# ACT empties the third product of a dense GNN stage, VectorE's short chains are woven, and neighbour scores are filled by scans

**Profiler page.** How to read it: one execution, slowest core, us unless ns; L and a number is a source line. 1 busy time by engine, 2 the same in 40 slices (tenths; PEclk the granted TensorE clock), 3 DMA queues, 4 the chain that set the end, 5 groups by cost and what they waited for, 6 DMA issues and landing times. The chain is left out here.

```text
span 7227.8 us, 96133 instructions
## 1 busy us (share of the span) xinstructions
PE 5041.7 (70%) x20944; PEld 3630.3 (50%) x20944; DVE 4928.0 (68%) x14135; ACT 2841.6 (39%) x7230; POOL 3519.6 (49%) x3081
## 2 busy tenths in 40 slices
PE   3188777777777747886677777777755554887565
PEld 1045666666666635554455544444433333665554
DVE  4177888888888866674799746666656666775554
ACT  0004666665666634443344434444432222442110
POOL 3702333333333348884888444434327663444776
PEclk8599888888898878888788889999976676998777
DMA  1003555555555544442677633434425554443343
GB/s 45 5 0 132 208 202 213 210 210 208 200 213 210 209 147 132 137 136 86 197 254 250 219 116 117 126 117 124 126 87 153 179 184 149 130 127 119 128 143 131
DMA packets 650994, 1098.38 MB, mean 152 GB/s; under 512 B 88604, under 2 KB 471312, under 8 KB 650567
## 3 DMA queue, kind: packets, MB, share of 16 engines
q1 hardware_dynamic: 525252, 838.20, 34.0%
q0 software_dynamic: 125440, 257.10, 12.5%
HBM read 525.89 MB, written 577.35 MB: 153 GB/s over the span
## 5 line engine op out<-in xcount | busy, mean ns | idle before, releaser
L897 PE MATMUL mm<-wl,tt 128*128 128x264 f32 x1568 | 517.8, 488 | 381.6 <-DVE f1o L1036 374.7
L853 POOL DMA_INDIRECT xd<-in_x_dram,index x196 | 201.8, 1030 | 1192.3 <-DMA XD<-xd 1160.9
L897 PE MATMUL mm<-w,tt 128*128 128x264 f32 x3136 | 751.9, 392 | 30.7 <-DVE hr L1036 12.8
L1343 POOL DMA_INDIRECT aim<-F,index x392 | 601.7, 1535 | 119.5 <-issue 119.5
L897 PEld LDWEIGHTS mm<-w,tt 128*128 128x128 f32 x3136 | 591.3, 195 | 135.0 <-issue 35.3
L897 PEld LDWEIGHTS mm<-wl,tt 128*128 128x128 f32 x1568 | 358.3, 240 | 487.8 <-issue 397.6
L1499 ACT ACTIVATE rows<-acc 128x260 f32<-128x260 f32 (+1 forms) x588 | 227.5, 387 | 876.2 <-PE acc L1490 616.7
L1343 POOL DMA_INDIRECT got<-F,index x392 | 491.7, 1254 | 125.8 <-issue 116.5
L1486 PE MATMUL acc<-got,sel 128*128 128x260 f32 (+1 forms) x1176 | 458.1, 479 | 98.4 <-DVE sel L1462 47.5
L862 POOL DMA_INDIRECT place<-PLACE,place_ix x392 | 440.9, 1125 | 105.9 <-issue 105.9
L689 PE MATMUL ps_deg<-hot_hi,hot_lo 128*128 128x392 f32 x784 | 280.4, 518 | 238.9 <-DVE hot_hi L673 177.6
(11 more groups left out here) (301 smaller groups left out, 13594.6 us busy)
## 6 DMA issues: line engine op xcount, KB each, us to landing
F<-f1o SPq DMA_DIRECT2D x97, 544.0 KB
F<-f2o SPq DMA_DIRECT2D x97, 528.0 KB, 4.6
HL<-ho SPq DMA_DIRECT2D x97, 528.0 KB, 2.7
xin<-in_x_dram SPq DMA_DIRECT2D x97, 512.0 KB, 5.5
H<-h SPq DMA_DIRECT2D x97, 512.0 KB, 3.4
X<-x3o SPq DMA_DIRECT2D x97, 512.0 KB
out_dram<-oo SPq DMA_DIRECT2D x97, 512.0 KB
drow<-DSTF SPq DMA_DIRECT2D x84, 448.0 KB
```

Of the source, the lines that this page charges most:

```text
L853: nc.gpsimd.indirect_dma_start(out=xd[:, n % 2, t, :], out_offset=None, in_=x, in_offset=bass.IndirectOffsetOnAxis(ap=index[:, tile, 1:2], ...
L897: last = nc.tensor.matmul(mm[PAIR[stage, q]][:, r, 0:F2W], lhs[:, q, 2 * r + k, :], w[:, k, :], start=(k == 0), stop=(k == KB - 1))
L1343: nc.gpsimd.indirect_dma_start(out=buf[:, n % SLOTS, t, :], out_offset=None, in_=table, in_offset=bass.IndirectOffsetOnAxis(ap=index[:, n ...
```

**Old kernel.**

| | before |
|---|---|
| median of the timed runs | 7224.14 us (7223.27 to 7239.16) |
| profiled execution | 7229.9 us |
| its span in the profile | 7227.8 us |
| granted TensorE clock, mean | 0.847 |
| busy: PE / DVE / ACT / POOL | 5041.7 / 4928.0 / 2841.6 / 3519.6 us |
| dense stage, 1640 to 2140 us: PE / DVE / ACT busy | 379.85 / 405.84 / 304.73 us of 500 |
| softmax pass, 5400 to 6020 us: PE / DVE / ACT / POOL busy | 346.74 / 400.35 / 148.04 / 418.62 us of 620 |

**Task.**

```python
h = relu(layernorm(x));  feat1 = h @ W1                  # layer 0, first attention
g = elu(feat1 + b1);     feat2 = g @ W2; x1 = x + feat2 + b2
h2 = relu(layernorm(x1))
h_raw = h2 @ W.T + b                                     # layer 2 (the "third product" here)
h_dir = h_raw / max(norm(h_raw), 1e-12)
h_mag = sigmoid(x @ mag_w.T + mag_b) * 1.5
h = h_dir * h_mag
scores = h[src] @ a_s + h[tgt] @ a_t                     # the two dots are columns 256, 257 of h
mx = maximum(segment_max(scores, tgt), -1e9)
ex = exp(scores - mx[tgt]); se = segment_sum(ex, tgt)
agg = segment_sum(h[src] * (ex / (se[tgt] + 1e-10))[:, None], tgt)
x = x1 + clip_norm(expmap0(h + agg))
```

**Modification.** PE adds the third product's bias by a bf16 product of ones with three bf16 parts of the bias row, and ACT copies that product out of PSUM (DVE did). On DVE the short chains become generators, stepped between large operations: the expmap scales between the statistics of x1, the layer norm and reciprocal root between the sums for x3o, the magnitudes before and between the evictions of f1. The order of DVE's unit changes with it: x3o and oo now stand in its second half, g near its front. In the third softmax pass nothing is gathered for the targets: the own scores of all edges are kept in SBUF by an earlier pass (`hl_score`, one product more in each group there), and `fill_scores` spreads them over each segment by scans and transposes before the groups begin.

```diff
-                        link(V.tensor_copy(b2_parts[at_, :], part[at_, :]))
+                    for row, parts, w in ((rb2, b2_parts, D), (rbl, bl_parts, F2W)):
+                        link(V.memset(parts[:, :], 0.0))
+                        link(V.tensor_copy(left[:, 0:w], row[:, 0:w]))
+                        for k in range(3):
+                            at_ = slice(32 * k, 32 * k + 1)
+                            link(V.tensor_copy(part[:, 0:w], left[:, 0:w]))
+                            link(V.tensor_tensor(left[:, 0:w], left[:, 0:w], part[:, 0:w], ALU.subtract))
+                            link(V.tensor_copy(parts[at_, :], part[at_, 0:w]))
...
@@ -896,6 +899,9 @@
                             for k in range(KB):
                                 last = nc.tensor.matmul(mm[PAIR[stage, q]][:, r, 0:F2W], lhs[:, q, 2 * r + k, :],
                                                         w[:, k, :], start=(k == 0), stop=(k == KB - 1))
+                                if bias is not None and k == 0:
+                                    nc.tensor.matmul(mm[PAIR[stage, q]][:, r, 0:F2W], ones3[:, :], bias[:, :],
+                                                     start=False, stop=False)
                         last.then_inc(sem, 1)
...
-                                multiply_half(at, "c", q, turns_before(at.back(1), "c"), tt[2], wl, s["mmc_h"])
+                                multiply_half(at, "c", q, turns_before(at.back(1), "c"), tt[2], wl, s["mmc_h"], bl_parts)
...
+                        if d.alive(U):
+                            hold(act, s["ho"], d.n - 1, pa)
+                            hold(act, s["x3"], d.n - 1, pa)
+                            for q in range(2):
+                                hold(act, s["mmc_h"], d.n * 2 + (q + 1), pa)
+                                nc.scalar.activation(hr[:, d.slot, 2 * q:2 * q + 2, :], mm[PAIR["c", q]][:, :, 0:F2W],
+                                                     ACT.Copy).then_inc(s["hr_h"], 1)
...
                             V.bn_stats(st[:, r, :], xin[:, a.slot4, r, :])
 
-                    def statistics(at):
+                    def squares(at):
 
                         d = at.back(4)
-                        take(layernorm_stats(nc, link, st, mean[:, :], dm[:, :], var[:, 0:2 * G]))
                         if d.alive(U):
                             hold(dve, s["sq"], d.n + 1, pv)
-                            link(V.tensor_scalar(var[:, 2 * G:3 * G], n2[:, d.slot, :], 1e-24, None, ALU.max))
+                            link.go(V.tensor_scalar(var[:, 2 * G:3 * G], n2[:, d.slot, :], 1e-24, None, ALU.max))
+
+                    def statistics(at):
+
+                        yield from layernorm_stats(nc, link, st, mean[:, :], dm[:, :], var[:, 0:2 * G])
                         hold(dve, s["h1_h"], min_int(at.n * 2, 2 * U), pv)
                         hold(dve, s["h2"], min_int(at.n - 3, U), pv)
-                        rsq = rt[:, at.slot, :]
-                        take(rsqrt(nc, link, rsq, var[:, :], ra[:, :], ROOT))
+                        yield from rsqrt(nc, link, rt[:, at.slot, :], var[:, :], ra[:, :], ROOT)
+
+                    def shifts(at):
+
                         if at.back(-1).alive(U) or at.back(2).alive(U):
-                            V.scalar_tensor_tensor(nm[:, at.slot, :], mean[:, :], -0.5, rsq[:, 0:2 * G],
+                            V.scalar_tensor_tensor(nm[:, at.slot, :], mean[:, :], -0.5, rt[:, at.slot, 0:2 * G],
                                                    ALU.mult, ALU.mult).then_inc(s["stats"], 1)
-                        if d.alive(U):
-                            hold(dve, s["ho"], d.n - 1, pv)
-                            take(magnitude(nc, link, fac[:, d.slot, :], em[:, d.slot, :], rsq[:, 2 * G:3 * G],
-                                           un[:, :], unc[:, :], n2[:, d.slot, :]))
-                            dve.sem_inc(s["unc"], 1)
+
+                    def norms(at):
+
+                        d = at.back(4)
+                        hold(dve, s["ho"], d.n - 1, pv)
+                        hold(dve, s["tanh"], d.n, pv)
+                        yield from magnitude(nc, link, fac[:, d.slot, :], em[:, d.slot, :], rt[:, at.slot, 2 * G:3 * G],
+                                             un[:, :], unc[:, :], n2[:, d.slot, :])
+
+                    def scales(e):
+
+                        hold(dve, s["tanh"], e.n + 1, pv)
+                        yield from expmap_scale(nc, link, ga[:, :], th[:, :], unc[:, :], gb[:, :], gc[:, :])
+                        n = link.go(V.tensor_tensor(ga[:, :], ga[:, :], fac[:, e.slot, :], ALU.mult))
+                        yield
+                        link.need(n)
 
                     x_stats(At(0, 0, 0, 4))
                     link.restart()
-                    statistics(At(-1, -1, 3, 4))
-
-                    def evacuate(at, stage, sem, out_rows, row, done):
-
-                        for q in range(2):
-                            half = slice(2 * q, 2 * q + 2)
-                            hold(dve, s[sem], at.n * 2 + (q + 1), pv)
-                            V.tensor_tensor(out_rows[:, half, :], mm[PAIR[stage, q]][:, :, 0:F2W], wide(row, F2W, 2),
-                                            ALU.add).then_inc(s[done], 1)
+                    take(statistics(At(-1, -1, 3, 4)))
+                    shifts(At(-1, -1, 3, 4))
+
+                    def evacuate(at, stage, sem, out_rows, row, done, q):
+
+                        half = slice(2 * q, 2 * q + 2)
+                        hold(dve, s[sem], at.n * 2 + (q + 1), pv)
+                        V.tensor_tensor(out_rows[:, half, :], mm[PAIR[stage, q]][:, :, 0:F2W], wide(row, F2W, 2),
+                                        ALU.add).then_inc(s[done], 1)
 
                     def unit(at):
                         a, z, b, c, d, e = (at.back(k) for k in range(6))
                         link.restart()
-                        if e.alive(U):
-                            hold(dve, s["tanh"], e.n + 1, pv)
-                            take(expmap_scale(nc, link, ga[:, :], th[:, :], unc[:, :], gb[:, :], gc[:, :]))
-                            link(V.tensor_tensor(ga[:, :], ga[:, :], fac[:, e.slot, :], ALU.mult))
-                            hold(dve, x3_out[e.slot], 16 * e.use, pv)
-                            for r in range(G):
-                                last = V.scalar_tensor_tensor(x3o[:, e.slot, r, :], hr[:, e.slot, r, 0:D], ga[:, r:r + 1],
-                                                              x1[:, e.slot4, r, :], ALU.mult, ALU.add)
-                            last.then_inc(s["x3"], 1)
-                        if d.alive(U):
-                            hold(dve, s["ho"], d.n - 1, pv)
-                            hold(dve, s["x3"], d.n - 1, pv)
-                            evacuate(d, "c", "mmc_h", hr[:, d.slot, :, :], rbl, "hr_h")
-                            hold(dve, s["hr_h"], d.n * 2 + 2, pv)
-                            V.tensor_scalar(em[:, d.slot, :], hr[:, d.slot, :, 258], -87.0, None, ALU.max)\
-                                .then_inc(s["em"], 1)
                         if at.back(-1).alive(U):
                             x_stats(at.back(-1))
-                        if e.alive(U):
-                            hold(dve, s["x3"], e.n + 1, pv)
-                            hold(dve, o_out[e.slot], 16 * e.use, pv)
-                            V.tensor_tensor(oo[:, e.slot, :, :], x3o[:, e.slot, :, :], wide(gcn_const, D, G),
-                                            ALU.add).then_inc(s["oo"], 1)
                         if z.alive(U):
                             hold(dve, s["exp"], z.n + 1, pv)
                             hold(dve, s["tp_h"], turns_before(at, "a"), pv)
                             V.scalar_tensor_tensor(g[:, :, :], zm[:, :, :], -1.0, f1o[:, z.slot, :, 0:D],
                                                    ALU.add, ALU.max).then_inc(s["g"], 1)
+                        if d.alive(U):
+                            hold(dve, s["hr_h"], d.n * 2 + 2, pv)
+                            V.tensor_scalar(em[:, d.slot, :], hr[:, d.slot, :, 258], -87.0, None, ALU.max)\
+                                .then_inc(s["em"], 1)
                         if b.alive(U):
                             hold(dve, f2_out[b.slot], 16 * b.use, pv)
-                            evacuate(b, "b", "mmb_h", f2o[:, b.slot, :, :], rb2, "f2_h")
+                            for q in range(2):
+                                evacuate(b, "b", "mmb_h", f2o[:, b.slot, :, :], rb2, "f2_h", q)
                             hold(dve, s["f2_h"], b.n * 2 + 2, pv)
                             hold(dve, s["h2"], b.n - 3, pv)
                             V.tensor_tensor(x1[:, b.slot4, :, :], xin[:, b.slot4, :, :], f2o[:, b.slot, :, 0:D],
                                             ALU.add).then_inc(s["x1"], 1)
+                        steps = scales(e) if e.alive(U) else iter(())
```

(134 more changed lines are left out.)

**Forecast.** The prediction took DVE's work plus its wait for ACT's exponential to bound the dense unit, and DVE and PE the softmax group: 7224 + 165 (dense stage) - 70 (pass) + 15 (extras) = 7334 us, range 7170 to 7430.

**After the run.** New time over old: 1.0044, so close to no change.

The changed kernel takes 7260.68 us (median of 9 runs, 7245.26 to 7270.3) against 7223.71 us of the kernel before on the same chip (10 runs): ratio 1.0044, 95% interval 1.0032 to 1.0056. It is slower by about 0.4%, 37 us. The forecast was slower by 110 us.

The account below looks back on a forecast made before the run.

Parts of the forecast that it names:

- The dense unit would go from 20.4 to 22.1 us, +165 us: Dense stage, 98 units: 14 us of DVE work from g to unc plus an 8.1 us wait, +165 us.
- DVE waits for ACT's exponential: Dense unit: DVE stands still from about 1.6 to 8.1 us after unc, until the exponential that g needs.
- Moving the third product to ACT gains about 1.5 us of DVE's work, PE has room for its bias products: Dense unit: two hr evictions of 0.7 us leave DVE; PE has room for four small bias products.
- Weaving gives back 1 to 2 us a unit: Dense unit: chains of 0.17 us operations run between large DVE operations, giving back 1 to 2 us.
- The softmax pass gives 70 us: Last softmax pass: seven of 14 gathers go, a group falls from 22 to near 19.5 us, -70 us over 28 groups.
- The extras cost 15 us: Filling the scores, splitting the bias and keeping the scores together add about 15 us.
- 7334 us, range 7170 to 7430, slower by 1.5%: Whole kernel: forecast time and range from 7224 us before; slower was given a chance of 0.65.

**Why the prediction had the direction and mechanism right and the size wrong.**

The main cause of the measured outcome is that two effects of the change nearly cancel. The dense stage became 185 us longer (20.1 to 22.0 us a unit) because DVE's new order, with `g` close behind the clipped norm `unc` that ACT's tanh waits for, leaves DVE nothing to do while ACT works from the tanh to the exponential that `g` needs. The third softmax pass became 160 us shorter (22.7 to 16.8 us a group) because half of its gathers are gone; the prediction had put that at 70 us. With only the pass changed the kernel took 7075 us (ratio 0.9758); with the whole change but DVE's old order in the dense stage 6978 us (0.9692); with the whole change 7261 us (1.0044).

- *The dense unit would go from 20.4 to 22.1 us, +165 us.* Right in mechanism and close in size: 22.0 us. The two terms were a wait of about 8.1 us from `unc` to `g` (7.9 in the trace after) and 14 us of DVE's work from `g` to the next `unc` (14.6), read in one unit of 22.5 us. The base was a little off: 20.1 us a unit over the whole stage, so the loss was 185 us.
- *DVE waits for ACT's exponential.* Right, but not the whole of it: a second wait was nearly level with it. DVE's rows after name the load of x instead, 6.2 us a unit. SyncE issues its transfers in order, and that load stood behind the stores of x3o and oo, which the new order also delays. I had not seen that wait. It cost next to nothing of its own: with the load issued early the wait moved to ACT's exponential and the unit fell by 0.2 us (ratio 0.9988). With ACT's two copies behind the exponential the load held DVE again (ratio 1.0000), and with both edits the unit fell by 0.3 us (0.9972), since ACT then waited for PE's transposes. What lengthens the unit is what these three kernels share, `g` right behind `unc` and the x statistics: with DVE's unit put back in its old order, unwoven, the time fell to 6978 us.
- *Moving the third product to ACT gains about 1.5 us of DVE's work, PE has room for its bias products.* Right in direction. With DVE's old order the move left 19.3 us a unit against 20.2 us without it, 85 us over the stage, but the two traces come from two chips; by the ratios (0.9692 against 0.9758) it is 48 us, 0.5 us a unit. So it gave 0.5 to 0.9 us of the 1.4 us that the evictions took. In the trace a further 0.6 us a unit went into DVE's waits ahead of `g` (60 us over the stage, 37 of them put down to ACT's exponential, against 5 without the move).
- *Weaving gives back 1 to 2 us a unit.* Right in size, and it didn't help. By the start times of one unit before, the work moved between `g` and `unc` is 5.9 us (scales 1.6, x3o 1.6, em 0.2, oo 1.1, f1 evictions 1.3) and not 5.1. From `g` to `unc` were 10.5 us before and are 14.6 after, so weaving gave 10.5 + 5.9 - 14.6 = 1.8 us. The steps did get cheap: chained operations start 0.20 us apart when nothing stands between them, and the statistics of x1 start 0.40 us apart with a step between them instead of 0.33 us. But weaving also moved `unc` behind the evictions, and that alone cost 51 us against the kernel with the old order (7029 against 6978 us), though it took 0.6 us off DVE's chain. On why small operations are dear, the Trainium skill's page "VectorE: DVE Perf Modes", section on the TRN2 errata, says that each Vector or Scalar instruction on SBUF pays a fixed extra cost, whose share is the smaller the larger the operand is; the trace after agrees in so far as a scalar_tensor_tensor on 12 elements a partition takes 0.17 us and one on 256 takes 0.48.
- *The softmax pass gives 70 us.* This is the step that failed: the term was mis-sized. In the traces the pass gave 160 us from its first to its last addition of scores and 8.6 us more ahead of the first; by the ratio with only the pass changed, 175 us. The prediction set a group near 19.5 us, bound by DVE and PE, without working it out. The windows before had the number: DVE was busy 400.35 of 620 us in the pass, 65%, which is 14.7 of a group's 22.7 us, PE was busy 12.7 us of it, and POOL's gathers, 1.4 us each with their gap, come to 9.8 us once seven are left. So a group could fall to 14.7 us by DVE's work, and it came near that, 16.8 us.

That DVE became the bound is read from a stretch of the pass after, and from POOL's row for the whole pass:

```profile
5850.00:6040.00 190.00, 129.87 (x509) 80.34 (x508) 174.30 (x544) 64.11 (x254) 81.82 (x77) 0.79 0.75 242
```
```profile
L1396 POOL DMA_INDIRECT got<-HL,index x190 | 203.4, 1071 | 239.5 <-PE acc L1543 189.1 <-issue 50.4
```

DVE is busy 174.30 of 190 us, 92%, with PE at 68%; over the whole pass it is busy 397.9 of 454 us, 88%. POOL, which had 19.6 us of gathers a group, now waits 189.1 us for PE to free buffers. No run made DVE faster there, so that it is the bound is read from its busy share.

- *The extras cost 15 us.* They cost nothing in sum. Ahead of the dense stage the trace after is 5.7 us longer, but in the five other kernels with the bias split the first `g` starts between 613.3 and 619.6 us (614.5 before), so splitting the bias costs 6 us at most. The 8.3 us right behind the stage come with DVE's new order: with the old order put back that stretch takes 84.6 us, and 85.1 before. Filling the scores hides wholly behind the first gathers. Of the 12.4 us that the stretch up to the third pass got shorter, 8.6 are the seven gathers that no longer stand ahead of its first addition. The stretch behind the pass got 4.2 us shorter, which is less than it differs between the traces of all kernels (1198.6 to 1212.3 us).
- *7334 us, range 7170 to 7430, slower by 1.5%.* Measured: 7260.68 us, slower by 0.4%. The sum 7224 + 165 - 70 + 15 with the two measured stage terms is 7224 + 185 - 160 - 3 = 7246 us by the traces. The direction was right and the wide range held the time, but the loss was 37 us and not 110. That the sign came out too was in part luck: the loss is the small rest of two large terms, and the pass term alone missed by 90 us, where the whole forecast loss was 110.

Before, a group of the pass took 22.7 us though POOL's gathers fill only 19.6. POOL's row for the pass before has most of the other 3.1 us:

```profile
L1343 POOL DMA_INDIRECT got<-HL,index x194 | 208.4, 1074 | 135.5 <-PE acc L1490 79.4 <-issue 56.1
```

POOL stood still 79.4 us, 2.9 us a group, for PE to free the buffers. Open is what made PE late. Rows before put 127.5 us of ACT's idle time in the pass, in stretches of up to 17.3 us, to a transfer that ACT doesn't wait for; they are gone after. What held ACT there wasn't tried.

**What to carry to other kernels.**

When two engines hand work to each other once a unit, find the pair of handovers and count what each has to do between them: moving operations from one side of a handover to the other changes the unit even if no engine gets more work (here by about 250 us in 7000, weaving included). Put the operation that starts the other engine's chain as early as it can stand, and fill the time until its answer with independent work; weaving chains lost time where it delayed that start (51 us here). For the stretch that loses its bound, divide the busy time of every other engine there by its groups before guessing the next bound. And look at the order in which one engine issues its transfers: here a load issued behind late stores came late itself.

**What the runs showed of the hardware that I had not expected.**

PE ran the third product at half rate behind its wait of about 4 us for the f1 eviction: two matmul records took 1.22 us right behind it and 0.61 us with no wait ahead.

```profile
1630.92 1.22 PE L900 MATMUL mm<-wl,tt 128*128 128x264 f32 x2 [3.95 <-DVE f1o L1065]
1631.93 0.43 PE L903 MATMUL mm<-bl_parts,ones 96*128 96x264 bf16 x1
...
1646.96 0.61 PE L900 MATMUL mm<-wl,tt 128*128 128x264 f32 x2
1647.41 0.28 PE L903 MATMUL mm<-bl_parts,ones 96*128 96x264 bf16 x1
```

The granted clock was 0.50 from 1630.9 to 1636 us, 1.2 GHz, and 1.00 from 1646.9 to 1649.1, 2.4 GHz. Behind each of the 11 such waits between 1500 and 1750 us (3.95 to 4.86 us) the first bias product took 0.42 or 0.43 us instead of 0.28. The kernel before shows the same behind most of its waits, as at 1702.45 us (3.86 us for a half product, behind 3.70 us of wait), but once not (2.02 us behind 3.71). The mean granted clock of the stretch from 1640 to 2140 us was 0.89 in the kernel before, 0.88 in the changed kernel and 0.93 with DVE's old order, where most of these waits are 2.0 to 2.4 us and the first two records behind them took 0.68 us. That the clock didn't set the unit of the changed kernel is read from PE's busy share there, 74%; no run tried it.

A bias product of ones with a row of bf16 parts, 96 by 264, adds about 0.11 us at full rate to a run of products: half a product took 1.95 us before, as the row below shows, and 2.18 us with two of them (1646.96 to 1649.14).

```profile
1718.36 1.95 PE L897 MATMUL mm<-wl,tt 128*128 128x264 f32 x8
```
